# Moving one projection to another PSUM bank, and one semaphore for two copies, in an eight-core hybrid kernel

### What does this kernel compute?

```python
# Taylor and local attention (16 heads of 8)
h = rmsnorm(x, norm_w)
q, k, v = h @ Wq, h @ Wk, h @ Wv
q_phi, k_phi = taylor_feature_map(q @ Wqf), taylor_feature_map(k @ Wkf)
lin = linear_attention_causal(q_phi, k_phi, v)
win = sliding_window_attention(q, k, v)          # window of 64
x = x + concatenate([lin, win]) @ Wout

# six layers (8 heads of 16)
for i in range(6):
    xn = layernorm(x, ln1_w[i], ln1_b[i])
    q, k, v = xn @ wq[i], xn @ wk[i], xn @ wv[i]
    q, k = softmax(q, over the head), softmax(k, over the tokens)
    context = k.T @ v                            # per head
    x = (q @ context) @ wo[i] + bo[i] + x
    h = layernorm(x, ln2_w[i], ln2_b[i]) @ w1[i]
    x = leaky_relu(h, 0.01) @ w2[i] + x
```

### Which lines change?

Another bank for the queries, one semaphore for two copies.

`c_q` no longer claims bank 1 but the last bank, 7. In each layer the copies of `e_m` (ScalarE) and of the first query tile (VectorE) each add one to a shared semaphore `e_right`, which TensorE awaits once; the second query tile keeps its own semaphore, by a new name.

```diff
                 for k, (name, weights, banks) in enumerate((("c_k", c_w3[:, 1, :], None), ("c_qp", c_wqp[:, :], None),
-                                                            ("c_q", c_w3[:, 0, :], (1,)))):
+                                                            ("c_q", c_w3[:, 0, :], (ALL_BANKS[-1],)))):
                     o = claim(pe, name, "c_low", k + 1, banks)
...
-                o = claim(pe, ("e_m", l), "e_m", l + 1)
+                o = claim(pe, ("e_m", l), "e_right", T * (l + 1))
...
-                    o = claim(pe, ("e_qT", l, t), f"e_qT{t}", l + 1)
+                    o = claim(pe, ("e_qT", l, t), *(("e_right", T * (l + 1)), ("e_qT1", l + 1))[t])
...
-                pe.wait_ge(S("e_m"), l + 1)
-                for t in range(T):
-                    pe.wait_ge(S(f"e_qT{t}"), l + 1)
+                for t in range(T):
+                    pe.wait_ge(*((S("e_right"), T * (l + 1)), (S("e_qT1"), l + 1))[t])
                     done(mm(sums[t][:, 0:PM], e_qT[:, tile_cols(t)], e_m[:, :]))
...
# VectorE
-                dve.tensor_copy(e_qT[:, tile_cols(t)], bank(("e_qT", l, t))[:, 0:P]).then_inc(S(f"e_qT{t}"), 1)
+                dve.tensor_copy(e_qT[:, tile_cols(t)], bank(("e_qT", l, t))[:, 0:P]).then_inc(S("e_right"), 1)
...
# ScalarE
-                act.activation(e_m[:, :], bank(("e_m", l))[:, 0:PM], ACT.Copy, scale=e_krec[:, :]).then_inc(S("e_m"), 1)
+                act.activation(e_m[:, :], bank(("e_m", l))[:, 0:PM], ACT.Copy, scale=e_krec[:, :]).then_inc(S("e_right"), 1)
...
-                act.activation(e_qT[:, tile_cols(t)], bank(("e_qT", l, t))[:, 0:P], ACT.Copy).then_inc(S(f"e_qT{t}"), 1)
+                act.activation(e_qT[:, tile_cols(t)], bank(("e_qT", l, t))[:, 0:P], ACT.Copy).then_inc(S("e_qT1"), 1)
```

### What did one profiled run look like?

The page is one execution under the profiler, slowest core; times in us unless marked ns, Lnnn a source line. Parts: engine busy times, 40 slices in busy tenths (PEclk is TensorE's granted clock), DMA queues, the critical chain, the costliest instruction groups (busy, mean ns, idle before and its releaser), DMA issues. The chain is left out here.

```text
span 204.3 us, 4020 instructions; the slowest of 8 cores (202.0 to 204.3 us)
## 1 busy us (share of the span) xinstructions
PE 186.8 (91%) x1433; PEld 160.3 (78%) x1433; DVE 133.5 (65%) x471; ACT 91.7 (45%) x239; POOL 58.1 (28%) x103
## 2 busy tenths in 40 slices
PE   6778999997897999999988999999999999999995
PEld 5767966787765677878877989889989888889893
DVE  2368659768852897854687667567757676583484
ACT  2171418750522599965752432242424322423671
POOL 4507524706340585200204103230231032302120
PEclk9999999999979999999999999999999999999998
DMA  4999997000000000000000000000000000000000
GB/s 61 301 293 294 332 340 255 3 2 5 0 0 0 0 0 3 3 2 3 0 0 0 3 0 0 2 3 2 3 0 0 0 3 2 0 3 0 0 3 26
DMA packets 1859, 9.94 MB, mean 49 GB/s; under 512 B 224, under 2 KB 880, under 8 KB 1456
## 3 DMA queue, kind: packets, MB, share of 16 engines
q1 hardware_dynamic: 1840, 9.69, 15.5%
HBM read 9.56 MB, written 0.13 MB: 47 GB/s over the span
## 5 line engine op out<-in xcount | busy, mean ns | idle before, releaser
L351 PE MATMUL ps<-ident 128*128 128x128 f32 x202 | 31.4, 300 | 1.7 <-POOL ident L1797 1.6
L351 PEld LDWEIGHTS ps<-ident 128*128 128x128 f32 x202 | 28.2, 213 | 3.5 <-POOL ident L1797 1.6
L1855 POOL TENSOR_TENSOR e_rs<-e_var,neg_half 128x1 f32<-128x1 f32 x22 | 12.0, 551 | 58.4 <-DVE e_var L1005 58.4
L351 PE MATMUL ps<-xnT,w_e 128*128 128x128 f32 x120 | 17.3, 283 | 0.9 <-ACT xnT L1531 0.2
L351 PEld LDWEIGHTS ps<-xnT,w_e 128*128 128x128 f32 x120 | 14.7, 191 | 2.8 <-issue 2.7
L981 DVE TENSOR_TENSOR z<-ps,z 128x129 f32<-128x129 f32 x24 | 7.0, 291 | 13.1 <-PE ps L351 13.1
L1771 ACT ACTIVATE probs<-ps,e_cols 128x256 f32<-128x256 f32 x24 | 9.4, 475 | 12.7 <-PE ps L351 12.7
L981 DVE TENSOR_TENSOR xnT<-ps,turns 128x128 f32<-128x128 f32 x22 | 6.4, 290 | 10.8 <-PE ps L351 10.8
L1746 ACT ACTIVATE turns<-ps,w_c 128x128 f32<-128x128 f32 x22 | 7.4, 366 | 13.2 <-PE ps L861 8.1
L351 PE MATMUL ps<-w_e,probs 128*128 128x129 f32 x96 | 12.1, 278 | 0.0
L351 PEld LDWEIGHTS ps<-w_e,probs 128*128 128x128 f32 x96 | 11.2, 191 | 0.0
(11 more groups left out here) (288 smaller groups left out, 487.4 us busy)
## 6 DMA issues: line engine op xcount, KB each, us to landing
w_e<-in_w_e SPq DMA_DIRECT2D x1, 2505.0 KB, 29.4
w_b<-in_w_b SPq DMA_DIRECT2D x1, 2112.0 KB, 12.7
w_e<-in_w_e SPq DMA_DIRECT2D x1, 1670.0 KB, 23.5
w_e<-in_w_e SPq DMA_DIRECT2D x1, 835.0 KB, 17.6
w_d<-in_w_d SPq DMA_DIRECT2D x1, 776.0 KB, 15.1
w_f<-in_w_f SPq DMA_DIRECT2D x1, 512.0 KB, 6.7
w_c<-in_w_c SPq DMA_DIRECT2D x1, 396.5 KB, 13.0
w_a<-in_w_a SPq DMA_DIRECT2D x1, 192.0 KB, 4.6
```

What stands on the lines that cost most here:

```text
L351: return pe.matmul(o, lhsT, rhs, start=start, stop=stop, skip_group_check=True)
L1855: return pool.tensor_tensor(o, a, half, ALU.pow)
```

### How long did it take before?

| What | Value |
|---|---|
| Time, median of 3 runs | 217.13 us (217.17, 206.32, 217.13) |
| Profiled execution, its own time | 206.09 us |
| Span of the profiled core (slowest of 8) | 204.3 us (cores 202.0 to 204.3) |
| PE busy | 186.8 us, 91% |
| DVE busy | 133.5 us, 65% |
| ACT busy | 91.7 us, 45% |
| POOL busy | 58.1 us, 28% |

### Did it help?

Run time went down by 0.71%.

| | Before | After |
|---|---|---|
| Median of 5 runs | 217.13 us | 220.52 us |
| Lowest and highest | 205.84, 221.60 | 204.34, 220.78 |
| Three more runs of after | | 204.63, 204.59, 204.61 |

The ratio of after to before is 0.9929, with a 95% interval of 0.99 to 0.9957: about 0.7% faster.

A forecast was written before the change was run, and what follows sets the result against it. Stage C's start was taken as a chain of short steps waiting for each other, not a busy TensorE. Gains of 1.15 us there and 0.15 us in the layers, 1.3 us together, took 217.1 to 215.8 us, range 204.0 to 217.4.

The forecast's parts named there:

- The wait, and its releaser: Start of stage C: TensorE idles 0.93 us before the query projection, until VectorE's split of the feature queries releases bank 1.
- The size in this stage: Stage C: VectorE splits the queries from 65.55 instead of 66.75 us, masked keys follow 1.1 to 1.2 sooner; gain 1.15 us.
- Nothing else holds the stage: Stage C: scores, softmax and everything behind hang on queries and masked keys, so the 1.15 us gain passes through whole.
- The forecast's way to no gain: Stage C's ScalarE and GpSimd work collides, gain returned as waits before the last head group; semaphore costs 0.05 us per layer: 217.4 us.
- The layers: Before each layer's first sum one of three semaphore waits goes: at most 0.05 us each, 0.15 us for all six together.
- already met: In the layers, the wait other than that for VectorE's copy is already met, so dropping it gives at most 0.05 us.
- three waits ahead of the first product: In each layer TensorE awaits three semaphores before the first sum, and the change removes one.
- The sum: Whole kernel: 1.15 us from stage C plus 0.15 us from the layers gives 1.3 us.
- The figure that was put first: Whole kernel: 217.1 us less 1.3 us gives 215.8 us, between 204.0 and 217.4; within 2% at chance 0.95.
- The figure named beside it: Whole kernel: the profiled 206.1 us less the 1.3 us gain gives 204.8 us.

### Why was the prediction right, and where its numbers were off?

The main cause: the query projection of the Taylor and local attention no longer waits until VectorE has read the feature queries out of bank 1. That alone takes 1.20 us out of the stretch from the first projection to the first score (5.19 to 3.99 us) and 1.21 us out of the whole stage (46.86 to 45.65 us), of about 1.5 us in all. With only the bank changed, the stage had the full gain and the kernel took 204.64 us beside 205.97 of the kernel before. With the new bank and the old wait put in front of it, the stretch was back at 5.25 us.

- **The wait, and its releaser: right.** The forecast read from the old timeline that TensorE idled 0.93 us until VectorE's second split, and that this was the release of the bank. With the projection moved to bank 0 instead, whose holder is released one split (0.43 us) earlier, the projection started one split earlier and the stretch was 4.76 us. The Trainium skill, PSUM — Partial Sum Buffer, section "PSUM bank collisions raise a hardware error", says that PSUM should be guarded by semaphores bank by bank and not by address. By that rule the projection could not have gone into the free half of bank 1 either; no run here lets a write and a read of one bank meet.
- **The size in this stage: right, 0.06 us low.** Forecast were 1.15 us, from VectorE being free at the end of its second split; measured were 1.21. VectorE's third split now follows the second at once, so the queries' rest is ready 1.2 us sooner. That is more than the 0.93 us for which TensorE sat idle, and the rows show where the rest was. Without a wait one projection starts 0.16 us before the recorded end of the one ahead of it, so the start moved by 0.93 + 0.16 = 1.09 us. And the second of its two matmuls followed the first by 0.32 us after the idle time and follows by 0.22 us now, which is the last 0.10 us.
- **Nothing else holds the stage: right.** The gain of 1.20 us at the first score is 1.21 us at the head of the layers. The forecast's way to no gain was that ScalarE's and GpSimd's work would collide and hand the gain back, and that the shared semaphore would cost 0.05 us a layer. Neither came: the stage keeps its gain, and a layer is shorter.
- **The layers: right in kind, half the size.** The forecast gave the dropped wait at most 0.05 us in a layer, and 0.15 us for the six together. Measured was 0.05 us in every layer (13.70 to 13.65), so 0.3 us. The step that was mis-sized is the one that treated the second wait as almost free because it was "already met". The matrix copy, for which TensorE waited first, ended only 0.03 us before the query copy, and passing the second wait took 0.11 us, so that 0.08 us of it lay behind both copies. The first product starts 0.08 us sooner after the copy that releases it (0.147 us instead of 0.225); 0.03 us of that goes again, because the second product now has to wait for its own copy (the four matmuls take 0.71 us from first start to last end instead of 0.68). With the shared semaphore alone the kernel had a ratio of 0.998 (0.9965 to 0.9996). A long met wait put behind the shared one lengthened a layer by 0.09 us, the same wait ahead of it by nothing. The forecast also counted three waits ahead of the first product; two of the three are ahead of it, and the third, for the second query tile, stands ahead of the second product.
- **The sum: 0.2 us low; the figure named: off.** Forecast 1.3 us, by the stretches 1.21 + 6 x 0.05 = 1.5 us; the ratio of 0.9929 on the profiled 206.1 us is 1.5 us as well, 0.7% and so within 2%, as forecast. The figure that was put first, 215.8 us with a range of 204.0 to 217.4, took the old median of 217.1 us less the gain, on the assumption that the runs after would lie where the runs before did. They did not: the median after is 220.52 us, above that range, though the kernel is faster. The change is not the reason, as the kernel before was itself measured at 205.84 and at 221.60 us. The figure named beside it, 204.8 us from the profiled 206.1, is the one from which the change can be read; 204.6 us were measured.

The Trainium skill, Perfetto Trace Analysis, says in its section "Tensor Engine Instruction (MATMUL, LD_WEIGHTS)" that the recorded window of a matmul starts only after its semaphore wait, and in its section "Summary: the profiler window per engine type" that the spread of a VectorE instruction's semaphore update is outside its recorded window too. The traces agree: between the recorded end of the copy and the recorded start of the product lie 0.15 us with one wait and 0.26 us with a met one behind it, and neither is inside the copy or the product.

### What carries over to other kernels?

When an engine idles at the head of a chain, look who holds the buffer of the output, not only who makes the input: a bank whose reader has long finished turned the wait into nothing here, and the gain was the whole chain's shift (1.2 us), not the idle time of one engine (0.93 us). Where two producers finish closer together than the 0.11 us that one more wait took here (0.03 us in this kernel), one counted semaphore is better than two waits; where the waits must stay apart, see that the one met last comes last, since in the layers a met wait ahead of it cost nothing and one behind it about 0.1 us each time. Check the order in the trace: with the old wait put in front of the query projection, the program wrote the met wait first and the trace had it last. For gains this small compare fixed stretches of the traces, which repeat within 0.03 us, rather than totals.

### What did the runs show of the hardware that was not expected?

Just ahead of the Taylor and local attention (stage C, from 61 us) a core's clock may fall from one of its levels to the other, 2.4 to 1.2 GHz, and cores of one run differ in it. Windows of the kernel before, core 5 (window, then busy time of PE, PEld, DVE, ACT and POOL, then the granted clock):

```profile
54.00:56.00 2.00, 1.70 (x10) 1.26 (x10) 0.48 (x4) 0.00 (x0) 0.71 (x1) 1.00 0.00 0
56.00:58.00 2.00, 2.00 (x5) 0.93 (x4) 1.79 (x10) 0.70 (x2) 0.03 (x1) 0.52 0.00 0
58.00:60.00 2.00, 2.00 (x7) 1.29 (x6) 0.60 (x2) 0.60 (x1) 1.34 (x2) 0.50 0.00 0
```

And core 6 of the same execution:

```profile
56.00:58.00 2.00, 2.00 (x10) 1.21 (x10) 0.55 (x4) 0.00 (x0) 0.71 (x1) 1.00 0.00 0
58.00:60.00 2.00, 2.00 (x12) 1.44 (x12) 1.46 (x9) 1.19 (x3) 0.39 (x1) 1.00 0.00 0
```

The stretch from the second turn of the feed-forward layer ahead to that of stage C took 13.16 us on core 5, 10.12 us on core 6 and 11.74 to 11.78 us on the others; after the change it took 10.11 us on cores 4 and 6 and 11.77 us on 5 and 7. So up to 3 us of a core's span depend on whether and when the clock falls there, twice what the change brings, and they come and go with or without it. In the stretch before its fall core 5 sat idle for 0.53 us, but core 6, which kept its clock, had 0.52 us of idle time of the same kind; what decides it was not tried.

Where those 3 us go can be read, though. The same two cores, first 5 and then 6, with VectorE's normalised x and the `ident` matmuls (`keep_busy`) that TensorE runs ahead of the turn and that nothing reads:

```profile
58.70 0.60 DVE L1026 TENSOR_SCALAR xn<-x,mv,twin_rstd 128x128 f32<-128x128 f32 x2 [0.81 <-POOL twin_rstd L1855]
59.04 3.62 PE L351 MATMUL ps<-ident 128*128 128x128 f32 x16
...
60.34 0.60 DVE L1026 TENSOR_SCALAR xn<-x,mv,twin_rstd 128x128 f32<-128x128 f32 x2 [0.81 <-POOL twin_rstd L1855]
59.27 1.95 PE L351 MATMUL ps<-ident 128*128 128x128 f32 x16
```

From the second turn of the feed-forward layer the normalised x is ready after 10.00 us on both cores, as on every other core of all eight kernels' traces (10.00 to 10.01 us; cores 0 to 3 of the run after are left out). Core 6 then turns it 0.12 us later, at 61.06 us. On core 5 it lies ready from 59.30 us, and the turn starts only at 62.46, behind the 16 `ident` matmuls, which take 3.62 us there instead of 1.95. So the whole difference between the cores is the time by which these matmuls hold TensorE longer than x needs. Whether fewer of them would be faster was not tried.
